# AdaLN block on eight cores: feed-forward weights summed and quantized inside the attention, int32 turns, loaded diagonal matrices

## The chip, the cores and the metric

The kernel runs on all 8 NeuronCores of one Trainium2 chip, one batch row of 4096 tokens to a core, with no exchange between them. The time is device microseconds of the slowest core, a median over runs.

## What is computed

For each batch row: x plus a gated attention-like mixer, then plus a gated feed-forward block with ternary weights.

```
h = layernorm(x)*(1+ca)+sa
z = conv4(h @ in_proj_w)                  # causal, depthwise, 2080 channels
p_w = exp(clip(scale*s_raw)) * time_weight
phi = x_val[..., None] * theta            # 4 angles per channel
num_re, num_im, den = cumsum(p_w*poly*cos(phi)), cumsum(p_w*poly*sin(phi)), cumsum(p_w)
y = rmsnorm(num/den) @ [W_re; W_im];  x = x + ga * (y*silu(x_gate) @ out_proj_w)
h = layernorm(x)*(1+cb)+sb
bitlinear(x, w, b): xq = int8-like rounding of rmsnorm(x) per row
                    wq = clip(round(w/mean|w|), -1, 1)*mean|w|;   xq @ wq.T + b
x = x + gb * bitlinear(gelu(bitlinear(h, w1, b1)), w2, b2)
```

w1 and w2 have 4096 x 1024 elements each. The scale of each is the mean of its absolute values, so nothing of a weight can be rounded before all of it has been read once.

## The kernel before

Each engine runs a program of its own, written out by hand with semaphores. There are four stages: setup (`setup_*`, the modulation rows from wmod), attention (`a_*`), weight stage (`wq_*`), feed-forward (`b_*`).

**Attention.** 8 blocks t of 512 tokens, each with 8 channel groups oc of 128 channels: 64 groups G. All five engines step through the same loop over g, each with its own offset: iteration g makes the products z of group g+3, gate and phi of g+2, the sines of g+1 and the scan of g.
- ScalarE in iteration g: `aa_sincos(g+1)` (Abs into tb, sine, cosine), `aa_gate(g+2)`, `aa_phi(g+2)` (four products theta x cv, pol, then tb = phi + MAGIC, which rounds), `aa_z(g+3)` (zv, cv, zg out of psum), sums for the layernorm in two of eight iterations, `aa_sq(g)`.
- VectorE: `av_r(g+1)` (L592, phi minus its rounding, 2048 columns), `av_conv(g+2)` (L600, three steps), `av_scan(g)` (product, pair sum, scan of 2063 columns, even columns), the tail of the block before, `av_poly`, `av_yg`.
- TensorE: `ap_w(g-1)` (psYa, then psQ, which needs the squares), `ap_gc(g+2)` (gate convolution: four products with diagonal matrices dg), `ap_rp`, `ap_z`, `ap_zg`; in iterations oc 1 to 4 also the tail of block t-1 (`ap_sr`, `ap_o`), in oc 5 the transposes of the next block.
- GpSimd: `ag_diag(g+3)` (L489, makes the four 128x128 diagonals from the identity), `ag_halo(g+3)` (four copies of three columns), `ag_carry(g)`.
- SyncE: loads of x and of the residual rows xr, stores to xmid.

In iterations oc 3 and 4 the residual is added: eight half tiles through two buffers xr, each loaded, added to psX (L668) and stored to xmid, before the buffer's next load.

**Weight stage.** When all of xmid is stored, SyncE loads w1 and w2 in 32 pieces of 128x2048 f32 into two buffers wst. ScalarE casts each to bf16 into w1q or w2q (L1083), VectorE sums its absolute values (L1093). A product with ones adds over the partitions. VectorE rounds and clips w1q in the same loop as it sums w2 (L1113 to L1119). Then ScalarE scales and shifts w2q by 192 (L1088), VectorE shifts back, clips and multiplies by the gate gb (L1124 to L1130). 192 is added in bf16, where it rounds to whole numbers.

**Feed-forward.** 32 units of 128 tokens. TensorE: w1 products of unit u+1 into psH (L1444), w2 products of unit u into psO (L1459). The activations are quantized by VectorE and transposed by DMA (q1h to q1f, q2h to q2f).

## Time and profile before

| | |
|---|---|
| median of 3 runs | 2868.02 us (2865.97 to 2869.09) |
| the profiled execution | 2873.26 us |
| its span, slowest core (core 6) | 2871.7 us; the cores 2848.1 to 2871.7 |
| busy: PE, DVE, ACT, POOL | 2114.7, 2037.6, 1675.1, 993.0 us |
| mean granted TensorE clock | 0.859 |
| last xmid store landed, first weight load | 1753.27 us |
| first product on w2q | 2000.47 us |

Times in the trace count from the start of the span. The difference between the profiled execution's time and its span is 1.5 us.

### The profile page before, as it was taken

The numbers are of one execution on the slowest core, as the hardware profiler recorded it, in microseconds if no ns is written. First come the engines' busy times: TensorE is split into PE (matmuls) and PEld (weight loads), VectorE is DVE, ScalarE is ACT, GpSimd is POOL, SyncE is SP. The second block draws the span as 40 slices with busy tenths as digits, with TensorE's granted clock in tenths as the row PEclk, the third lists the DMA queues.
The fourth block names the chain that finished last, engine by engine and source line by source line (L and its number), as shares of the span: only waits on it lengthen the run. The fifth ranks groups of instructions, "written<-read, shape, count | busy, mean of one in ns | idle before, by whom it ended". The sixth has DMA issues, their size and how long they took to land.

```text
span 2871.7 us, 30458 instructions; the slowest of 8 cores (2848.1 to 2871.7 us)
## 1 busy us (share of the span) xinstructions
PE 2114.7 (74%) x8344; PEld 912.6 (32%) x8490; DVE 2037.6 (71%) x2153; ACT 1675.1 (58%) x1742; POOL 993.0 (35%) x1498
## 2 busy tenths in 40 slices
PE   5836677677676786777767851014999999999998
PEld 0212233233233332333333320001444444444443
DVE  0238687787786877877778752788777777777774
ACT  0048898787886987978879741462333333333332
POOL 0015363262251632624425300003444444444441
PEclk8868788788788898888888965556999999999999
DMA  9710101202002011020010106741333333233332
GB/s 249 259 33 1 31 8 30 60 1 79 11 1 81 9 30 60 0 81 9 10 50 1 54 16 196 240 147 23 96 70 96 88 82 96 70 96 83 86 89 56
DMA packets 212167, 199.34 MB, mean 69 GB/s; under 512 B 171880, under 2 KB 172009, under 8 KB 207774
## 3 DMA queue, kind: packets, MB, share of 16 engines
q1 hardware_dynamic: 208942, 185.98, 23.3%
q0 software_dynamic: 3056, 11.40, 1.7%
q8 instruction: 70, 1.15, 0.2%
q14 instruction: 99, 0.81, 0.1%
HBM read 127.41 MB, written 33.57 MB: 56 GB/s over the span
## 4 chain that ended last, share of the span: by engine, by line
PE 49%; ACT 16%; DVE 10%; DMA 8%; issue 7%; DVEq 4%; ACTq 3%; SPq 2%; POOL 1%; POOLq 0%
PE psO L1459 15%; PE psH L1444 15%; PE psZg L901 5%; PE psQ L932 5%; DMA xmid<-xr 3%; ACT sq L798 3%; DVE So L634 2%; PE psZv L882 2%; DMA wst<-w1T 2%; PE psR L283 2%; PE psZg L893 2%; ACT phi L778 2%; ACT hbf L725 1%; DVEq L1115 1%; ACT sq L795 1%
## 5 line engine op out<-in xcount | busy, mean ns | idle before, releaser
L1444 PE MATMUL psH<-w1q,q1f 128*128 128x512 bf16 x2007 | 451.0, 383 | 63.8 <-ACTq L1420 33.3
L1459 PE MATMUL psO<-w2q,q2f 128*128 128x512 bf16 x2007 | 447.3, 380 | 9.4 <-DMA q2f<-q2h 7.3
L1418 ACT ACTIVATE h_act<-psH 128x1024 bf16<-128x1024 f32 x128 | 131.0, 1023 | 533.7 <-DVEq L1340 528.9
L489 POOL TENSOR_SCALAR dg<-identb,wcv_sb 128x128 f32<-128x128 bf16 x256 | 424.0, 1671 | 39.7 <-DVEq L417 23.2
L932 PE MATMUL psQ<-sq,gs_sb 128*32 128x512 bf16 x512 | 200.9, 563 | 235.1 <-ACT sq L798 235.1
L478 POOL COPY zv<-halo 128x3 f32<-128x3 f32 x64 | 65.9, 1029 | 840.2 <-ACT zg L752 840.2
L1444 PEld LDWEIGHTS psH<-w1q,q1f 128*128 128x128 bf16 x2048 | 201.5, 98 | 308.2 <-issue 70.5
L634 DVE TENSOR_TENSOR_SCAN So<-mask,psm 128x2063 bf16<-128x2063 bf16 x64 | 285.3, 4458 | 9.0
L1459 PEld LDWEIGHTS psO<-w2q,q2f 128*128 128x128 bf16 x2048 | 201.0, 98 | 250.8 <-issue 11.0
L901 PE MATMUL psZg<-zg,dg 128*128 128x512 f32 x512 | 263.8, 661 | 13.7 <-POOLq L482 13.7
L1336 DVE SCALAR_TENSOR_TENSOR psH<-psH,cB,b1B 128x1024 f32<-128x1024 f32 x128 | 165.1, 1290 | 35.8 <-PE psH L1444 26.7
L600 DVE SCALAR_TENSOR_TENSOR cv<-zv,wcv_sb,cv 128x512 f32<-128x512 f32 x192 | 144.6, 753 | 45.3 <-POOLq L482 35.3
L1344 DVE TENSOR_REDUCE cB<-h_act 128x1 f32<-128x1024 bf16 x128 | 156.1, 1220 | 24.5 <-issue 24.5
L764 ACT ACTIVATE tb<-phi 128x2048 f32<-128x2048 f32 x64 | 121.8, 1904 | 84.7 <-DVE phi L592 84.7
L932 PEld LDWEIGHTS psQ<-sq,gs_sb 128*32 128x32 bf16 x512 | 60.5, 127 | 345.1 <-issue 334.6
L778 ACT ACTIVATE phi<-cv,th_sb 128x512 f32<-128x512 f32 x256 | 162.9, 709 | 0.0
L767 ACT ACTIVATE SC<-phi 128x2048 bf16<-128x2048 f32 x64 | 122.0, 1907 | 64.3 <-PE psQ L932 64.1
L623 DVE TENSOR_TENSOR SC<-SC,g_bf 128x4096 bf16<-128x4096 bf16 x64 | 146.7, 2293 | 15.4 <-issue 15.4
L901 PEld LDWEIGHTS psZg<-zg,dg 128*128 128x128 f32 x512 | 104.6, 217 | 164.8 <-issue 164.8
L592 DVE SCALAR_TENSOR_TENSOR phi<-tb,phi 128x2048 f32<-128x2048 f32 x64 | 146.0, 2282 | 2.4 <-issue 1.6
L1167 POOL TENSOR_SCALAR cB<-cB 128x1 f32<-128x1 f32 x192 | 135.6, 706 | 33.8 <-issue 33.8
L1421 ACT ACTIVATE junk<-h_act 128x1024 bf16<-128x1024 bf16 x128 | 135.3, 1057 | 13.8 <-issue 1.1
(182 smaller groups left out, 3624.4 us busy)
## 6 DMA issues: line engine op xcount, KB each, us to landing
wmh<-wmod SPq DMA_DIRECT2D x16, 1536.0 KB, 25.2
x_sb<-x SPq DMA_DIRECT2D x32, 512.0 KB, 6.8
xr<-x SPq DMA_DIRECT2D x64, 256.0 KB, 3.3
xmid<-xr SPq DMA_DIRECT2D x64, 256.0 KB, 3.5
wst<-w1T SPq DMA_DIRECT2D x16, 1024.0 KB, 6.4
wst<-w2T SPq DMA_DIRECT2D x16, 1024.0 KB, 5.2
x_sb<-xmid SPq DMA_DIRECT2D x32, 512.0 KB, 3.3
out<-x_sb SPq DMA_DIRECT2D x32, 512.0 KB, 3.0
```

The lines of the kernel that those rows point to most:

```text
L489: i = e.tensor_scalar(out=dg_sb[G % 2][:, d * 128:(d + 1) * 128], in0=ident[:], scalar1=wcv_sb[:, (8 + oc) * 4 + d: (8 + oc) * 4 + d + 1], ...
L592: e.scalar_tensor_tensor(out=phi[b][:], in0=tb[:], scalar=MAGIC, in1=phi[b][:], op0=ALU.subtract, op1=ALU.subtract).then_inc(v_r, 1)
L600: e.scalar_tensor_tensor(out=two(cv_sb[b][:]), in0=dei(zv_sb[b][:, d:d + T]), scalar=wcv_sb[:, oc * 4 + d:oc * 4 + d + 1], in1=two(cv_sb[b ...
L623: e.tensor_tensor(out=sc, in0=sc, in1=g_bf[b][:].unsqueeze(1).broadcast_to([128, 8, T]), op=ALU.mult)
L634: e.tensor_tensor_scan(out=So[b][:, 0:8 * SL - 1], data0=mask[:, 1:8 * SL], data1=psm[:, 1:8 * SL], initial=0.0, op0=ALU.mult, op1=ALU.add)
L778: e.activation(out=phi[b][:, m * T:(m + 1) * T], in_=cv_sb[b][:], func=AF.Copy, scale=col(th_sb, oc * 4 + m))
L901: i = e.matmul(psZg[:], dg_sb[G % 2][:, d * 128:(d + 1) * 128], zg_sb[G % 2][:, d:d + T], start=(d == 0), stop=(d == 3))
L932: i = e.matmul(psQ[0:K, :], gs_sb[:, oc * K:(oc + 1) * K], sq[:, k * T:(k + 1) * T], start=(oc == 0 and k == 0), stop=(oc == 7 and k == 7))
L1336: e.scalar_tensor_tensor(out=slot(u, p), in0=slot(u, p), scalar=col(cB[u % 4], 13), in1=b1B[:, p * D:(p + 1) * D], op0=ALU.mult, op1=ALU.add)
L1344: e.reduce_max(out=col(cB[u % 4], 28 + p), in_=h_act[:, p * D:(p + 1) * D], axis=AX, apply_absolute_value=True)
L1444: i = e.matmul(ph, q1f[:, fc * 128:(fc + 1) * 128], w1q[:, fc * FF + n0:fc * FF + n0 + 512], start=(fc == 0), stop=(fc == 7))
L1459: i = e.matmul(ph, q2f[:, fc * 128:(fc + 1) * 128], w2q[:, fc * D + nn * 512:fc * D + (nn + 1) * 512], start=(fc == 0), stop=(fc == 31))
```

## The change

Five parts:

1. **Sums of the weights (groups 0 to 31).** GpSimd loads pieces of 128x1024 f32 into two buffers wstg, two per group. ScalarE takes Abs with accumulation of both between the sines and the gate (`aa_wsum`). VectorE, TensorE and VectorE make the two scales in iterations 32 and 33.
2. **Quantization (groups 34 to 63).** GpSimd loads the 64 pieces again; per piece two tensor_scalar operations (scale and min 1; max -1 and plus 192, out to bf16) and a store to the DRAM tensor wqd (`ag_wquant`). 64 pieces in 30 iterations, so two or three in each.
3. **Weight stage.** It is gone. ScalarE's queue loads w1q in four pieces and w2q in four from wqd. VectorE subtracts 192 from w1q between its steps of unit 0; ScalarE subtracts it from w2q after unit 0, VectorE multiplies w2q by gb. b_vector, b_scalar and bp_w1/bp_w2 have waits for these.
4. **int32 turns.** `aa_phi` writes theta x cv as int32, which rounds; `av_r` computes theta x cv minus that in four operations of 512 columns. The MAGIC pass and tb are gone; Abs is taken in place, after the sine. phi has one buffer in place of two. The sine and the scan wait for p_wm (psYa products) and a_sq in place of p_w (psQ products).
5. **Diagonal matrices** come by DMA from the input gdiag (256 KB a group, SyncE's queue) in place of GpSimd's four operations.

GpSimd's carry now stands ahead of its halo copies.

```diff
-            phi = [sb(f"phi{i}", (128, MM_ * T), F32, SA) for i in range(2)]
-            tb = sb("tb", (128, MM_ * T), F32, SA)
+            phi = sb("phi", (128, MM_ * T), F32, SA)
...
+            wstg = [sb(f"wstg{i}", (128, D), F32, SA) for i in range(2)]
+            wout_q = [sb(f"wout_q{i}", (128, D), BF16, SA) for i in range(2)]
...
+            def a_diag(e, G):
+                if G >= 2:
+                    e.wait_ge(p_gc, G - 1)
+                e.dma_start(out=dg_sb[G % 2][:],
+                            in_=ap["gdiag"][:, (G % 8) * 512:(G % 8 + 1) * 512]) \
+                    .then_inc(d_dg[G % 2], 16)
...
+            def ag_wquant(e, c):
+                n = 64 + c
+                st, o = wstg[n % 2], wout_q[c % 2]
+                e.wait_ge(d_wl[n % 2], 16 * (n // 2 + 1))
+                e.tensor_scalar(out=st[:], in0=st[:], scalar1=col(smallc, 1 + 2 * (c // 32)),
+                                scalar2=1.0, op0=ALU.mult, op1=ALU.min)
+                e.drain()
+                if c >= 2:
+                    e.wait_ge(d_wo_q[c % 2], 16 * (c // 2))
+                e.tensor_scalar(out=o[:], in0=st[:], scalar1=-1.0, scalar2=192.0,
+                                op0=ALU.max, op1=ALU.add)
+                e.drain()
+                e.dma_start(out=wqd[:, c * D:(c + 1) * D], in_=o[:]) \
+                    .then_inc(d_wo_q[c % 2], 16)
+                if n + 2 < 128:
+                    ag_wload(e, n + 2)
...
+            def ag_weights(e, g):
+                if 0 <= g < NSUM:
+                    for c in range(64 * g // NSUM, 64 * (g + 1) // NSUM):
+                        e.wait_ge(a_wsum, c + 1)
+                        ag_wload(e, c + 2)
+                k = g - NSUM - 2
+                if k == 0:
+                    e.wait_ge(v_wsc, 1)
+                if 0 <= k < NQ:
+                    for c in range(64 * k // NQ, 64 * (k + 1) // NQ):
+                        ag_wquant(e, c)
...
+            def aa_wsum(e, g):
+                if 0 <= g < NSUM:
+                    for c in range(64 * g // NSUM, 64 * (g + 1) // NSUM):
+                        e.wait_ge(d_wl[c % 2], 16 * (c // 2 + 1))
+                        e.activation(out=wstg[c % 2][:], in_=wstg[c % 2][:], func=AF.Abs,
+                                     accum_out=col(wqc, 4 + c))
+                        e.drain().then_inc(a_wsum, 1)
...
-                e.scalar_tensor_tensor(out=phi[b][:], in0=tb[:], scalar=MAGIC,
-                                       in1=phi[b][:], op0=ALU.subtract,
-                                       op1=ALU.subtract).then_inc(v_r, 1)
+                for m in range(MM_):
+                    i = e.scalar_tensor_tensor(out=phi[:, m * T:(m + 1) * T],
+                                               in0=cv_sb[b][:],
+                                               scalar=col(th_sb, oc * 4 + m),
+                                               in1=phi[:, m * T:(m + 1) * T].bitcast(I32),
+                                               op0=ALU.mult, op1=ALU.subtract)
+                i.then_inc(v_r, 1)
...
-                e.activation(out=tb[:], in_=phi[b][:], func=AF.Abs)
                 if G >= 2:
-                    e.wait_ge(p_w, G - 1)
-                e.activation(out=SC[b][:, MM_ * T:], in_=phi[b][:], func=AF.Sin,
-                             scale=-TWOPI)
-                e.drain()
-                e.activation(out=SC[b][:, 0:MM_ * T], in_=tb[:], func=AF.Sin,
+                    e.wait_ge(p_wm, G - 1)
+                    e.wait_ge(a_sq, G - 1)
+                e.activation(out=SC[b][:, MM_ * T:], in_=phi[:], func=AF.Sin,
+                             scale=TWOPI)
+                e.drain()
+                e.activation(out=phi[:], in_=phi[:], func=AF.Abs)
+                e.drain()
+                e.activation(out=SC[b][:, 0:MM_ * T], in_=phi[:], func=AF.Sin,
...
+            def wq_scalar(e):
                 e.wait_ge(v_res, 8 * NT)
                 e.wait_ge(d_st[0], 64 * NT)
                 e.wait_ge(d_st[1], 64 * NT)
+                e.wait_ge(g_car, NG)
+                e.wait_ge(d_wo_q[0], 16 * 32)
+                e.wait_ge(d_wo_q[1], 16 * 32)
+                e.wait_ge(d_rB, 32)
+                e.wait_ge(d_m[0], 16)
+                w1v = w1q[:].rearrange("p (f n) -> p f n", f=8)
+                w1d = wqd[:, 0:8 * FF].rearrange("p (f n) -> p f n", f=8)
+                for p in range(4):
+                    e.dma_start(out=w1v[:, :, p * D:(p + 1) * D],
+                                in_=w1d[:, :, p * D:(p + 1) * D]).then_inc(d_w1[p], 16)
+                for p in range(4):
+                    e.dma_start(out=w2q[:, p * 8 * D:(p + 1) * 8 * D],
+                                in_=wqd[:, 8 * FF + p * 8 * D:8 * FF + (p + 1) * 8 * D]) \
+                        .then_inc(d_w2[p], 16)
...
+                    if i == 0:
+                        wq_vector2(e)
```

**ScalarE, one iteration of the attention, first half.** Before (block 3; sines of one group, gate and phi of the next, z of the one after, squares of the first):

```order
L764 ACTIVATE tb<-phi 128x2048
L767 ACTIVATE SC<-phi 128x2048
L770 ACTIVATE SC<-tb,halfpi 128x2048
L758 ACTIVATE gate<-psZg,cbv_sb 128x512
L778 ACTIVATE phi<-cv,th_sb 128x512 x4
L782 ACTIVATE pol<-cv,w 128x512
L785 ACTIVATE tb<-phi 128x2048
L745 COPY zv<-psZv 128x512
L746 ACTIVATE cv<-psZv,cbv_sb,wcv_sb 128x512
L752 COPY zg<-psZg 128x512
L795 ACTIVATE sq<-So 128x8x256
L798 ACTIVATE sq<-SC 128x8x256
```

and the same iteration of the change:

```order
L870 ACTIVATE SC<-phi 128x2048
L873 ACTIVATE phi<-phi 128x2048
L875 ACTIVATE SC<-phi,halfpi 128x2048
L566 ACTIVATE wstg,wqc<-wstg 128x1024 x2
L861 ACTIVATE gate<-psZg,cbv_sb 128x512
L883 ACTIVATE phi<-cv,th_sb 128x512 x4
L888 ACTIVATE pol<-cv,w 128x512
L848 COPY zv<-psZv 128x512
L849 ACTIVATE cv<-psZv,cbv_sb,wcv_sb 128x512
L855 COPY zg<-psZg 128x512
L898 ACTIVATE sq<-So 128x8x256
L901 ACTIVATE sq<-SC 128x8x256
```

One pass of 2048 columns (L785) is gone, Abs has moved behind the first sine, and two sums of 1024 columns stand ahead of the gate.

**GpSimd, one iteration of the attention, second half.** Before:

```order
L489 TENSOR_SCALAR dg<-identb,wcv_sb 128x128 x4
L478 COPY zv<-halo 128x3
L478 COPY zg<-halo 128x3
L481 COPY halo<-zv 128x3
L481 COPY halo<-zg 128x3
L499 COPY car<-So 128x8
L502 COPY psm<-car 128x8
```

and of the change (L537 and L542 are the two operations on a piece, L545 its store, L531 the load of a later piece):

```order
L513 COPY car<-So 128x8
L516 COPY psm<-car 128x8
L504 COPY zv<-halo 128x3
L504 COPY zg<-halo 128x3
L507 COPY halo<-zv 128x3
L507 COPY halo<-zg 128x3
L537 TENSOR_SCALAR wstg<-wstg,smallc 128x1024
L542 TENSOR_SCALAR wout_q<-wstg 128x1024
L545 DMA wqd<-wout_q 128x1024
L531 DMA wstg<-w2T 128x1024
L537 TENSOR_SCALAR wstg<-wstg,smallc 128x1024
L542 TENSOR_SCALAR wout_q<-wstg 128x1024
```

Four operations of 128 columns have given way to four (in some iterations six) of 1024 columns with their DMAs; they stand behind the halo copies and ahead of the next carry.

**ScalarE, from the attention into the feed-forward part.** Before:

```order
L816 ACTIVATE sr_sb<-sr_sb 32x512
L1083 ACTIVATE w1q<-wst 128x2048 x16
L1083 ACTIVATE w2q<-wst 128x2048 x16
L1088 ACTIVATE w2q<-w2q,smallc 128x2048 x16
L1410 ACTIVATE junk,cB<-hln 128x1024
L1418 ACTIVATE h_act<-psH 128x1024
```

and of the change:

```order
L919 ACTIVATE sr_sb<-sr_sb 32x512
L1167 DMA w1q<-wqd 128x8x1024 x4
L1170 DMA w2q<-wqd 128x8192 x4
L1465 ACTIVATE junk,cB<-hln 128x1024
L1473 ACTIVATE h_act<-psH 128x1024
L1476 ACTIVATE junk,cB<-h_act 128x1024
...
L1476 ACTIVATE junk,cB<-h_act 128x1024
L1188 ACTIVATE w2q<-w2q 128x2048 x16
L1473 ACTIVATE h_act<-psH 128x1024
```

48 passes have become 16, and these stand behind the gelu of unit 0 and ahead of that of unit 1; the eight loads stand ahead of unit 0's square.

## Rows read from the trace of the kernel before

**Rows 1.** Windows: busy us (x instructions) of each engine, granted clock, DMA share, GB/s

```profile
core 6: us, PE busy (x) PEld busy (x) DVE busy (x) ACT busy (x) POOL busy (x), PEclk, DMA share, GB/s
...
1200.00:1400.00 200.00, 146.78 (x538) 63.79 (x544) 158.57 (x141) 167.70 (x161) 82.79 (x90) 0.85 0.10 32
...
1756.00:1900.00 144.00, 0.58 (x2) 0.50 (x2) 99.32 (x78) 59.21 (x31) 1.00 (x2) 0.50 0.76 254
```

**Rows 2.** Timelines by engine, 1753 to 2014 us: start, duration, engine, line

```profile
1753.27 72.20 SPq L1077 DMA_DIRECT2D wst<-w1T  x16
...
1907.48 30.40 ACT L1088 ACTIVATE w2q<-w2q,smallc 128x2048 bf16<-128x2048 bf16 x16 [5.51 <-DVEq L1108]
...
1919.67 0.69 DVE L1127 TENSOR_SCALAR w2q<-w2q 128x2048 bf16<-128x2048 bf16 x1
1920.44 1.29 DVE L1130 TENSOR_TENSOR w2q<-w2q,gb_bf 128x1024 bf16<-128x1024 bf16 x2
...
2000.47 13.98 PE L1459 MATMUL psO<-w2q,q2f 128*128 128x512 bf16 x62
```

**Rows 3.** Timeline of ScalarE, 1094 to 1282 us

```profile
1094.01 1.91 ACT L764 ACTIVATE tb<-phi 128x2048 f32<-128x2048 f32 x1 [8.62 <-DVE phi L592]
...
1149.06 1.91 ACT L767 ACTIVATE SC<-phi 128x2048 bf16<-128x2048 f32 x1 [1.95 <-PE psQ L932]
...
1157.14 1.91 ACT L785 ACTIVATE tb<-phi 128x2048 f32<-128x2048 f32 x1
...
1220.48 1.07 ACT L713 ACTIVATE xnbf<-x_sb 128x1024 bf16<-128x1024 f32 x1
...
1223.07 1.06 ACT L713 ACTIVATE xnbf<-x_sb 128x1024 bf16<-128x1024 f32 x1 [0.21 <-issue]
...
1281.65 1.91 ACT L764 ACTIVATE tb<-phi 128x2048 f32<-128x2048 f32 x1 [6.95 <-DVE phi L592]
```

**Rows 4.** Timeline of VectorE, 1116 to 1253 us

```profile
1116.54 2.37 DVE L557 SCALAR_TENSOR_TENSOR cs<-zs,wcv_sb,cs 32x512 f32<-32x512 f32 x3 [8.03 <-ACT cs L736]
...
1141.29 2.28 DVE L592 SCALAR_TENSOR_TENSOR phi<-tb,phi 128x2048 f32<-128x2048 f32 x1
1144.33 2.40 DVE L600 SCALAR_TENSOR_TENSOR cv<-zv,wcv_sb,cv 128x512 f32<-128x512 f32 x3 [0.76 <-POOLq L482]
...
1159.61 2.28 DVE L592 SCALAR_TENSOR_TENSOR phi<-tb,phi 128x2048 f32<-128x2048 f32 x1
...
1224.48 2.51 DVE L600 SCALAR_TENSOR_TENSOR cv<-zv,wcv_sb,cv 128x512 f32<-128x512 f32 x3
...
1252.62 0.69 DVE L668 TENSOR_TENSOR xr<-xr,psX 128x512 f32<-128x512 f32 x1 [3.33 <-DMA xr<-x]
```

**Rows 5.** Timelines of GpSimd and VectorE: diagonals, x + b2, a scan, two quantizations

```profile
1164.57 9.38 POOL L489 TENSOR_SCALAR dg<-identb,wcv_sb 128x128 f32<-128x128 bf16 x4 [0.26 <-issue]
...
1248.19 2.34 POOL L489 TENSOR_SCALAR dg<-identb,wcv_sb 128x128 f32<-128x128 bf16 x4 [0.26 <-issue]
...
1915.31 2.34 POOL L1186 TENSOR_TENSOR x_sb<-x_sb,b2gbB 128x1024 f32<-128x1024 f32 x1 [1.62 <-DVEq L1316]
...
1982.06 0.19 POOL L1202 TENSOR_TENSOR cB<-cB 128x2 f32<-128x2 f32 x1 [0.24 <-issue]
...
1169.09 4.46 DVE L634 TENSOR_TENSOR_SCAN So<-mask,psm 128x2063 bf16<-128x2063 bf16 x1
...
1917.24 0.96 DVE L1326 TENSOR_SCALAR q1h<-hln,cB 128x1024 f16<-128x1024 f32 x1
...
1979.95 0.75 DVE L1326 TENSOR_SCALAR q1h<-hln,cB 128x1024 f16<-128x1024 f32 x1
```

**Rows 6.** DMA issues (KB each, us to landing), a window, and SyncE's timeline at the start

```profile
x_sb<-xmid SPq DMA_DIRECT2D x32, 512.0 KB, 3.3
...
sbB<-rowsd POOLq DMA_DIRECT2D x1, 512.0 KB, 10.8
...
20.00:50.00 30.00, 22.15 (x44) 3.74 (x43) 0.00 (x0) 0.00 (x0) 0.00 (x0) 0.89 1.01 265
...
8.29 5.72 SPq L165 DMA_DIRECT2D th_sb<-th_all  x1
```

More of the change, by code:

```diff
@@ new lines, in av_wscale @@
+            def av_wscale(e):
+                e.wait_ge(p_wsum, 1)
+                e.tensor_scalar(out=wqc[:, 2:4], in0=psRp[:, 0:2],
+                                scalar1=1.0 / (FF * D), scalar2=1e-5,
+                                op0=ALU.mult, op1=ALU.max)
+                e.drain()
+                for wi in range(2):
+                    e.reciprocal(out=col(smallc, 2 * wi + 1), in_=col(wqc, 2 + wi))
+                    e.tensor_scalar(out=col(smallc, 2 * wi), in0=col(wqc, 2 + wi),
+                                    scalar1=1.0 / 127.0, scalar2=None, op0=ALU.mult)
+                e.drain().then_inc(v_wsc, 1)
@@ new lines, in wq_scalar2 @@
+            def wq_scalar2(e):
+                for p in range(4):
+                    e.wait_ge(d_w2[p], 16)
+                    for k in range(4):
+                        w = w2q[:, (4 * p + k) * 2048:(4 * p + k + 1) * 2048]
+                        i = e.activation(out=w, in_=w, func=AF.Copy, bias=-192.0)
+                    i.then_inc(a_w2, 1)
+            def wq_vector2(e):
+                for p in range(4):
+                    e.wait_ge(a_w2, p + 1)
+                    for k in range(8):
+                        w = w2q[:, (8 * p + k) * D:(8 * p + k + 1) * D]
+                        i = e.tensor_tensor(out=w, in0=w, in1=gb_bf[:], op=ALU.mult)
+                    i.then_inc(v_w2, 1)
```

253 lines of the change are left out of this document (111 added, 142 removed).

## The prediction

> **What bounds the kernel now.** I read the stretches first: how busy each engine is in the attention, in the gap after it, and in the feed-forward part [rows 1]. In 200 us of attention no engine is full: ScalarE 168 us, VectorE 159, TensorE 147, GpSimd 83. From 1756 to 1900 us TensorE does 0.58 us of work while the DMA engines are busy 76% of the time and VectorE 99 of 144 us. This is the weight stage. SyncE issues its first load at 1753.27; the first product that reads w2q starts at 2000.47, and from there TensorE has no gap [rows 2]. So 247.2 us lie between the attention and the steady feed-forward part, whose length I take as unchanged.
>
> Then the chain and the timelines of the attention, which runs eight channel groups per block of 512 rows. ScalarE starts the same instruction (L764) at 1094.01 and at 1281.65, so a block takes 187.6 us, 23.5 per group [rows 3]. In a plain group ScalarE is the tight engine: it waits only for TensorE's psQ products before the first sine, 1.95 us [rows 3], in four of the eight groups of a block, so 1.0 us a group. VectorE is close behind: from phi at 1141.29 to phi at 1159.61 is 18.3 us, with 0.76 us of waiting for GpSimd's halo copies in it [rows 4]. So ScalarE has to lose much before VectorE holds it, and VectorE can lose little.
>
> **The weight stage.** Removed behind the attention: 33.6 MB of f32 loads, 32 reductions, 32 casts, and the rounding passes. What is left: 16.8 MB of bf16 weights. At the best sustained load rate in the trace, 265 GB/s [rows 6], that is 63 us. I lay it out from 1753.27 as zero. The weight loads are issued by ScalarE after two broadcast rows have landed; those took 10.8 us before [rows 6], so about 12. Then a 2.1 MB piece lands every 8 us: the four w1 pieces at 20, 28, 36, 44, the four w2 pieces at 52, 60, 68, 76, plus 4 us for the x rows and b1 that share the engines. VectorE's subtraction takes eight 1024-wide instructions, half of 0.69 each [rows 2], 2.8 us a piece, so the fourth w1 piece is usable at 51, its products end at 55, and gelu, squares and maxima of unit 0 end near 59. ScalarE's subtraction on w2q is 16 instructions of the kind that took 30.4 us for 16 [rows 2], 7.6 a piece; the last piece lands at 80 and is done at 88. VectorE's multiplication by the gate took 1.29 us for two [rows 2], so 5.2 a piece: 93. Behind it on VectorE stand the statistics of unit 2 and the first psH evacuation of unit 1, for which ScalarE's gelu and TensorE's fourth w1 product of unit 1 wait: 1.5 + 1.3 + 1.0 + 3.5 gives about 101 for the first psO. I add 4 for DMA transposes that share the engines with the weights: **105 in place of 247, a gain of 142 us**. Bounds: 95 (hidden broadcasts), 150 (third rival).
>
> **ScalarE and VectorE in every group.** ScalarE loses the rounding pass over tb, 1.91 us (L785) [rows 3]. It also loses most of the psQ wait: the sine now waits for p_wm, whose products stand ahead of psQ, and for its own squares. Two drains more around Abs cost about 0.2. That is 1.91 + 1.0 - 0.2 = 2.7 us a group if ScalarE alone decides. VectorE's one phi instruction of 2.28 us becomes four of 512 columns. Three dependent ones with drains take 2.40 [rows 4], so four independent ones lie between 2.3 and 3.2; I take 2.7, +0.4, and expect 0.5 to 0.9 back because halo copies get in after a quarter of phi and `pol` comes earlier. VectorE's floor is then about 17.6 in a plain group that now takes about 19, so it gives back 1.4 us, no more than half of ScalarE's 2.7. The groups with the residual tail are held by a chain of psX products, a store and a reload of xr, where VectorE waits 3.33 us for the load [rows 4], and keep their length.
>
> **First half (32 groups).** ScalarE also sums two pieces: 1024-wide with accumulation, two such start 1220.48 to 1223.07 apart [rows 3], 2.6 us with reads and drains. It stands before the gate and phi, so all of it is on ScalarE's row. 2.6 - 2.7 = -0.1 us a group: nothing. Cover of the loads: they are issued after the halo copies and needed some 9 us later, past the squares and both sines; a 512 KB load that had the engines to itself landed in 3.3 us [rows 6], and this one comes from GpSimd's queue with a second behind it. The diagonals come over SyncE's queue a group ahead; they stand behind the stores of the tail but one group early. I take **0 us, from -10 to +15**.
>
> **Second half (30 groups).** Without any new hold: 1.4 us x 30 = **-43 us** (with the residual groups counted, 11.4 per block of eight). Against it stand 64 pieces of two GpSimd operations of 128x1024, 4.27 operations a group, against four of 128x128 before. This price is not in the trace. Upwards: the diagonals took 0.585 us each where nothing held them (2.34 for four) [rows 5]; if all beyond the 0.2 us start grows with columns, 1024 columns take 3.0 us. Downwards: GpSimd's tensor_tensor of 128x1024 takes 2.34 us reading two tensors, and 0.19 for two columns [rows 5]; 1.05 ns per element read gives 1.27 us for one input. The shape and type are those of tensor_tensor, so I take a value nearer to this: **1.6 us**.
>
> What it costs is decided by VectorE. Four diagonals stretched to 9.38 us beside scan and multiplications, 2.34 alone [rows 5]: GpSimd runs only between VectorE's instructions that read two SBUF tensors. The reverse is also seen: three convolution steps took 2.51 us in place of 2.40 beside diagonals [rows 4], and a VectorE quantization took 0.96 in place of 0.75 while the 2.34 us tensor_tensor still had 0.41 us to run [rows 5]. It got in 0.2 us before GpSimd's end. So an operation of 1.6 us holds VectorE for 1.4 us, less the 0.1 us that lies between its dependent instructions anyway (1919.67 + 0.69 to 1920.44 [rows 2]): 1.3. 4.27 of them are 5.5 us; I take a sixth off for meetings with psum-reading instructions: 4.6 us a group. Two of eight groups hide it: the one with the transposes, where VectorE waits 8.03 us for ScalarE's cs, and the first residual one, where it waits for products and loads [rows 4]; so 4.6 x 6/8 = 3.5 a group, **+104 us over 30**. GpSimd's own work is then 2.1 x (2 x 1.9 + 1.1 of issues) + 2.5 = 13 us plus blocked time, below 23: it keeps up, and carry and halo, behind it on the engine, are on time.
>
> The Trainium skill has the rule in SBUF — State Buffer, section on SBUF's two sides: VectorE with two SBUF inputs and a reading GpSimd instruction take the shared pair exclusively for the whole instruction. By it the term is what I have. The stretch from 0.75 to 0.96 agrees that someone waits, but not for the whole instruction. GPSIMD Engine Reference, section on elementwise accounting, has 769 ns for 512 elements; an estimate by that page would be 1.54 us for 1024 and about 5 us less in the sum.
>
> **Sum.** -142 + 0 - 43 + 104, and +1 for the scale computed between groups 32 and 33: **-80 us**. The profiled execution took 2873.3 us (its span is 2871.7), 5 above the median of 2868.0. 2873 - 80 = 2793, against the median **2788 us**.
>
> **The rivals.**
> (1) Slower. GpSimd's two operations run at the diagonals' pace, 3.0 us: each holds VectorE 2.7, x 4.27 x 5/6 = 9.6 a group, in six of eight, and 3 more per block in the other two: 7.6 x 30 = +228. Sum -142 - 43 + 228 + 1 = +44, some 2912. It decides above about 2.5 us an operation, where the term reaches 184. For it: 0.585 us for only 128 columns. Against: tensor_tensor with twice the reads takes 2.34. 17%.
> (2) GpSimd never holds VectorE: the reads run ahead into a buffer. For it: a scan at 1169.09 kept its 4.46 us [rows 5] in the middle of four diagonals that ran from 1164.57 to 1173.95. Then -184: 2684. Against: the 0.96 row. 15%.
> (3) The weights land late. SyncE stood 5.72 us at one 16 KB load while larger ones filled its queue [rows 6]. If ScalarE stands so at its eight issues, its square for unit 0 waits behind them, and w1 products start after 60; with transposes crawling beside the weights the stretch is 150: 2833. 13%.
> (4) The rest, 5%: GpSimd late with halo copies, or loads of the sums late, no change or slower.
>
> **How the numbers follow.** My forecast, operations of 1.3 to 2.2 us, has 50%: 2750 to 2845. With both faster rivals' ends and the slow one's lower part, 8 in 10 is 2670 to 2895. About 0.2% can be told from no change. Faster: forecast 50, rival (2) 15, rival (3) 13, and 1 of rival (1) = 79%; same 3; slower 18.
>
> **What would show it.** GpSimd's tensor_scalar lines: mean duration, and start-to-start. VectorE's conv, SC and scan lines longer, or more idle ahead of them, from group 34 on and not before it. Block length in the first half about 187, in the second about 203 (176 by rival 2, above 230 by rival 1). No psQ wait ahead of the sine. First psO about 105 us after the last xmid store. I am wrong if the second half is shorter than the first, if GpSimd waits for nothing, or if the weight stage exceeds 150.

## The result, and the profile after

The changed kernel took 2955.84 us (median of 4 runs, the lowest 2953.23) against 2868.56 for the kernel before on the same chip: a ratio of 1.030, 95% interval 1.028 to 1.032. It is 3% slower, where 80 us less were forecast, and outside the range of 2670 to 2895. The profiled execution has a span of 2952.1 us on its slowest core, before 2871.7.

Windows of the kernel after (columns as in [rows 1]): second half of the attention, and the stretch behind it.

```profile
core 2: us, PE busy (x) PEld busy (x) DVE busy (x) ACT busy (x) POOL busy (x), PEclk, DMA share, GB/s
...
1200.00:1400.00 200.00, 134.92 (x461) 57.74 (x460) 144.28 (x139) 122.88 (x130) 152.56 (x95) 0.79 0.32 97
1951.00:2081.00 130.00, 40.30 (x128) 15.13 (x129) 65.13 (x110) 44.35 (x37) 26.11 (x51) 0.62 0.57 178
...
```

Against [rows 1] ScalarE falls from 168 to 123 us in 200 and GpSimd rises from 83 to 153: in the second half the engine that was the idlest is the busiest, and all others wait. Its busy time is 76% of the stretch; its timeline shows what the rest is. One group of two pieces, kernel after (start, duration, engine, line, operation, idle time before it):

```profile
1497.84 4.21 POOL L537 TENSOR_SCALAR wstg<-wstg,smallc 128x1024 f32<-128x1024 f32 x1 [0.28 <-issue]
1502.27 4.57 POOL L542 TENSOR_SCALAR wout_q<-wstg 128x1024 bf16<-128x1024 f32 x1 [0.22 <-issue]
1507.40 0.62 POOL L545 DMA_DIRECT2D wqd<-wout_q  x1 [0.56 <-issue]
1508.02 0.54 POOL L531 DMA_DIRECT2D wstg<-w2T  x1
1508.59 4.91 POOL L537 TENSOR_SCALAR wstg<-wstg,smallc 128x1024 f32<-128x1024 f32 x1
1513.90 3.64 POOL L542 TENSOR_SCALAR wout_q<-wstg 128x1024 bf16<-128x1024 f32 x1 [0.40 <-issue]
1518.10 0.60 POOL L545 DMA_DIRECT2D wqd<-wout_q  x1 [0.57 <-issue]
1518.71 0.54 POOL L531 DMA_DIRECT2D wstg<-w2T  x1
1519.23 0.33 POOL L513 COPY car<-So 128x8 bf16<-128x8 bf16 x1
1523.25 0.22 POOL L516 COPY psm<-car 128x8 bf16<-128x8 bf16 x1 [3.69 <-issue]
...
1525.10 4.20 POOL L537 TENSOR_SCALAR wstg<-wstg,smallc 128x1024 f32<-128x1024 f32 x1 [0.28 <-issue]
```

The period is 1525.10 - 1497.84 = 27.3 us, and no wait in it is for another engine. Four operations take 17.3 us. The rest is issues and, between the two carry copies, 3.69 us in which only a drain stands (there GpSimd waits for its own earlier work). Over 1200 to 1750 us GpSimd idles 76.3 us so ahead of `psm` L516, and the waits of all engines are a chain that starts at its halo copies (waiting instruction, releaser, us in total, times, longest):

```profile
...
PE psZg L1005 <- POOLq L508: 118.2, 16, 13.6
DVE cv L698 <- POOLq L508: 106.8, 16, 15.4
ACT gate L861 <- PE psZg L1005: 106.4, 15, 16.0
POOL psm L516 <- issue: 76.3, 18, 7.1
ACT SC L870 <- DVE phi L687: 67.0, 12, 13.1
```

In [rows 4] the convolution waited 0.76 us for the same copies. Its neighbour on VectorE, in the same group as above:

```profile
1497.71 3.10 DVE L698 SCALAR_TENSOR_TENSOR cv<-zv,wcv_sb,cv 128x512 f32<-128x512 f32 x3 [14.97 <-POOLq L508]
...
1505.53 4.46 DVE L732 TENSOR_TENSOR_SCAN So<-mask,psm 128x2063 bf16<-128x2063 bf16 x1 [0.21 <-issue]
```

The three convolution steps took 2.40 us before and 3.10 beside a 4.2 us operation of GpSimd; the scan keeps its 4.46 here [rows 5]. How long GpSimd holds VectorE in all is seen in a plain group, from scan to scan, of the kernel after, and then in the same group of experiment e1 below, where GpSimd's operations are short (columns as in [rows 1]):

```profile
1414.00:1441.20 27.20, 15.86 (x52) 6.90 (x50) 18.50 (x14) 15.04 (x15) 20.65 (x15) 0.81 0.23 67
```

```profile
1359.03:1377.86 18.83, 13.73 (x52) 5.93 (x50) 16.19 (x15) 14.51 (x14) 9.04 (x14) 0.91 0.33 99
```

VectorE's instructions take 18.50 us in place of 16.19: four operations of GpSimd hold it for 2.3 us. Its idle time is the larger part, 8.7 us of 27.2. It waits for copies that take 0.19 us each: 15 us in the group above, 6.7 on average over the 16 waits from 1200 to 1750.

The stretch behind the attention is 133.1 us from the first x load (1948.03) to the first psO (2081.14), against 247.2 [rows 2]. TensorE in it, kernel after:

```profile
1997.97 5.21 PE L1503 MATMUL psH<-w1q,q1f 128*128 128x512 bf16 x16 [64.53 <-DMA q1f<-q1h]
2007.77 5.30 PE L1503 MATMUL psH<-w1q,q1f 128*128 128x512 bf16 x16 [4.58 <-DVE w1q L1178]
...
2075.71 5.59 PE L1503 MATMUL psH<-w1q,q1f 128*128 128x512 bf16 x16 [19.19 <-ACTq L1475]
2081.14 4.05 PE L1518 MATMUL psO<-w2q,q2f 128*128 128x512 bf16 x18
```

ScalarE in it, then VectorE:

```profile
1961.78 17.73 ACTq L1167 DMA_DIRECT2D w1q<-wqd  x4
1979.82 12.15 ACTq L1170 DMA_DIRECT2D w2q<-wqd  x4
...
2037.39 28.91 ACT L1188 ACTIVATE w2q<-w2q 128x2048 bf16<-128x2048 bf16 x16 [0.15 <-issue]
```

```profile
1961.75 1.28 DVE L1355 SCALAR_TENSOR_TENSOR hln<-x_sb,cB,cb1B 128x1024 f32<-128x1024 f32 x1 [7.72 <-DMA cb1B<-rowsd]
1976.63 1.28 DVE L1359 SCALAR_TENSOR_TENSOR hln<-hln,cB,sbB 128x1024 f32<-128x1024 f32 x1 [13.60 <-POOLq L1225]
```

The weights are not late: in the DMA view a piece of either matrix lands some 24 us after its issue. What is late is unit 0, by three waits: 13.6 us for GpSimd, which waits for b1 and two rows before its first square root; 16.1 us for the transpose of q1 beside the weights, 3.1 for the next one; and 9.8 us per w1 piece (1997.97 to 2007.77, and so on to the fourth), since the subtraction on piece p+1 stands behind the evacuation of piece p on VectorE. Then ScalarE's 28.9 us on w2q start only when unit 0 is through.

**Where the 80 us are.** I cut the execution at the 33rd scan (L634 before, L732 after), at the last issue of an xmid store, and at the first psO. The columns of the table are used for all experiments below. "Blocks" are means over 8 groups, scan to scan, of blocks 2 to 4 and of blocks 6 and 7; "second" is from scan 33 to the last store; "stretch" from there to the first psO. What follows psO is 870.7 to 871.2 us in the kernels where it is undisturbed.

```
kernel                   blocks 2-4  blocks 6-7  to scan 33  second  stretch   span
before                        192.3       187.3       981.6   767.6    251.3  2871.7
after                         196.9       236.7       995.4   949.0    136.7  2952.1
e1_short_ops                  197.0       194.5       992.0   789.2    145.8  2798.1
e2_half_pieces                194.8       203.5       989.1   834.5    144.8  2839.4
e3_sync_issues                195.9       218.5       992.5   886.4    140.8  2890.7
e4_turns_diagonals            178.8       179.0       926.9   736.6    250.1  2784.3
e6_late_issues                196.9       216.1       994.0   869.5    141.1  2875.7
e7_scalar_rounds              196.8       200.6       988.0   827.6    149.2  2835.9
e8_ffn_start                  197.8       237.0       993.9   944.1    121.8  2930.6
e9_scalar_and_start           196.9       203.2       992.3   837.8    104.0  2839.5
e10_schedule                  197.2       197.8       997.9   816.7    109.5  2794.9
e11_one_pool_op               197.0       200.6       991.1   840.2    139.1       -
e12_cast_in_dram              184.2       181.1       942.4   747.4    205.6  2766.3
```

After against before: +13.8 to scan 33, +181.4 in the second half, -114.6 in the stretch, -0.2 behind it: +80.4, the difference of the spans. These are the slowest cores, and the cores of one execution differ by up to 19 us in the first half. By the medians of the eight cores the three terms are +20.7, +177.0 and -110.2; for e4 against before they are -44.1 and -33.2 where the table has -54.7 and -31.0. The profiled execution of e11 ran at a lower granted clock (0.80 to 0.81 over the span) than the others, so its span is left out; that of e9 lost 34 us behind psO.

### The profile page after: what moved, and what is told of

The parts are those of the page before. It is cut to its first block, busy times and chain, and to the rows that moved or that the text cites. A ratio compares the mean times of both kernels' runs of the same rounds, so it can differ in the third digit from the quotient of the medians.

```text
span 2952.1 us, 31276 instructions; the slowest of 8 cores (2930.9 to 2952.1 us)
## 1 busy us (share of the span) xinstructions
PE 2192.9 (74%) x8488; PEld 935.6 (32%) x8488; DVE 2005.0 (68%) x2264; ACT 1572.6 (53%) x1774; POOL 1172.8 (40%) x1561
## 3 DMA queue, kind: packets, MB, share of 16 engines
q1 hardware_dynamic: 211646, 169.27, 20.7%
q0 software_dynamic: 26576, 95.24, 10.8%
## 4 chain that ended last, share of the span: by engine, by line
PE 38%; ACT 15%; POOLq 13%; issue 10%; DVE 7%; DMA 7%; POOL 6%; SPq 2%; DVEq 1%; ACTq 1%
PE psO L1518 15%; PE psH L1503 15%; POOLq L544 7%; POOL wstg L537 4%; POOLq L539 4%; DMA xmid<-xr 3%; PE psR L286 2%; ACT phi L883 2%; ACT SC L875 2%; ACT wstg L566 2%; DVE phi L687 2%; ACT phi L873 2%; ACT SC L870 2%; DVE So L732 2%; DMA xr<-x 1%
## 5 line engine op out<-in xcount | busy, mean ns | idle before, releaser
L1473 ACT ACTIVATE h_act<-psH 128x1024 bf16<-128x1024 f32 x128 | 131.1, 1024 | 547.1 <-DVEq L1385 542.4
L1005 PE MATMUL psZg<-zg,dg 128*128 128x512 f32 x512 | 300.0, 739 | 161.4 <-POOLq L508 161.4
L732 DVE TENSOR_TENSOR_SCAN So<-mask,psm 128x2063 bf16<-128x2063 bf16 x64 | 290.1, 4533 | 13.2 <-issue 13.1
L1037 PE MATMUL psQ<-sq,gs_sb 128*32 128x512 bf16 x512 | 176.4, 507 | 150.2 <-ACT sq L901 149.9
L537 POOL TENSOR_SCALAR wstg<-wstg,smallc 128x1024 f32<-128x1024 f32 x64 | 279.8, 4371 | 9.5 <-issue 8.4
L542 POOL TENSOR_SCALAR wout_q<-wstg 128x1024 bf16<-128x1024 f32 x64 | 268.2, 4190 | 27.6 <-issue 27.6
L698 DVE SCALAR_TENSOR_TENSOR cv<-zv,wcv_sb,cv 128x512 f32<-128x512 f32 x192 | 160.7, 837 | 144.2 <-POOLq L508 134.0
L513 POOL COPY car<-So 128x8 bf16<-128x8 bf16 x64 | 53.7, 839 | 502.7 <-DVEq L735 502.7
L687 DVE SCALAR_TENSOR_TENSOR phi<-cv,th_sb,phi 128x512 f32<-128x512 f32 x256 | 178.7, 759 | 2.1 <-issue 2.1
L883 ACT ACTIVATE phi<-cv,th_sb 128x512 int32<-128x512 f32 x256 | 163.0, 710 | 0.0
L898 ACT ACTIVATE sq<-So 128x2048 bf16<-128x2048 bf16 x64 | 122.4, 1912 | 40.7 <-DVEq L735 37.5
L1027 PE MATMUL psYa<-SC,bd_sb 128*128 128x256 bf16 x512 | 82.6, 316 | 81.7 <-DVE SC L736 81.5
```

Source lines behind the costliest of these rows:

```text
L537: e.tensor_scalar(out=st[:], in0=st[:], scalar1=col(smallc, 1 + 2 * (c // 32)), scalar2=1.0, op0=ALU.mult, op1=ALU.min)
L542: e.tensor_scalar(out=o[:], in0=st[:], scalar1=-1.0, scalar2=192.0, op0=ALU.max, op1=ALU.add)
L687: i = e.scalar_tensor_tensor(out=phi[:, m * T:(m + 1) * T], in0=cv_sb[b][:], scalar=col(th_sb, oc * 4 + m), in1=phi[:, m * T:(m + 1) * T]. ...
L732: e.tensor_tensor_scan(out=So[b][:, 0:8 * SL - 1], data0=mask[:, 1:8 * SL], data1=psm[:, 1:8 * SL], initial=0.0, op0=ALU.mult, op1=ALU.add)
L883: i = e.activation(out=phi[:, m * T:(m + 1) * T].bitcast(I32), in_=cv_sb[b][:], func=AF.Copy, scale=col(th_sb, oc * 4 + m))
L1005: i = e.matmul(psZg[:], dg_sb[G % 2][:, d * 128:(d + 1) * 128], zg_sb[G % 2][:, d:d + T], start=(d == 0), stop=(d == 3))
```

## The experiments

**e1, e2: what of the second half are the operations?**

```
e1:  nn = D if c < 2 else 128        # both operations on [:, 0:nn]
e2:  if c % 2 == 0:                  # both operations left out for odd pieces
```

> The changed kernel with GpSimd's two quantization operations of the second half on 128 columns of a piece in place of 1024 (seven eighths of each weight row are not quantized; only pieces 0 and 1 are whole). Loads, stores and waits stay. Theory A (the operations, 3.6 to 4.4 us each, fill GpSimd, and the halo and carry copies queued behind them come late): the second half falls back to about the length of the first, some 190 us per block, and the kernel takes 2720 to 2790. Rival C (the 64 loads and stores through GpSimd's queue, and the idle stretch of 4 us that follows a DMA issue between the two carry copies, cost the time): it stays above 2880.

> The changed kernel with the two operations left out for every odd piece (they are loaded and stored unquantized). Tells a full queue from a held VectorE. Theory A (GpSimd is the full engine): with some 9 us less of own work a group it is no longer full, and nearly all of the loss of the second half goes, not half of it: 2740 to 2780. Rival B (each operation holds VectorE or lengthens its work by a fixed amount): half of the loss in blocks 5 to 8, some 226 us against an unheld second half, stays: 2830 to 2860.

e1: ratio to before 0.974 (0.971 to 0.976), 2792.0 in its best run, 2 us above A's range. The second half is 160 us shorter than in the changed kernel, with all loads and stores still there. Rival C falls. e2: ratio 0.990 (0.987 to 0.993), 2842.7 us. This is what rival B gave and not what I had written for A: half of the operations gone takes 114.5 us, and 45.3 over e1 remain. Its trace says why both readings were too simple. GpSimd in a group of e2, where the second piece has no operations:

```profile
1194.42 0.53 POOL L531 DMA_DIRECT2D wstg<-w1T  x1
1194.94 0.26 POOL L513 COPY car<-So 128x8 bf16<-128x8 bf16 x1
1200.21 0.22 POOL L516 COPY psm<-car 128x8 bf16<-128x8 bf16 x1 [5.01 <-issue]
...
1201.85 4.20 POOL L538 TENSOR_SCALAR wstg<-wstg,smallc 128x1024 f32<-128x1024 f32 x1 [0.28 <-issue]
```

The idle stretch between the carry copies is there with nothing queued before it but issues, 5.0 us long. VectorE still waits for the halo copies (19.9 us from 1200 to 1400), in a kernel whose GpSimd has time left. What such a stretch costs is for e6 to say.

**e3, e6: the issues.** In e3 SyncE issues the second half's stores and loads. In e6 GpSimd does, but one piece later, right ahead of a long operation:

```
e3:  e.drain().then_inc(g_wq, 1)       # GpSimd; SyncE: wait g_wq, store, load
e6:  if c: ag_wmove(e, c - 1)          # store of c-1 and load of c+1, then the
     e.wait_ge(d_wl[n % 2], ...)       # two operations of piece c
```

> The changed kernel, its whole computation kept; in the second half SyncE issues the stores of the quantized pieces and the next loads, GpSimd only computes. Theory A with a second part (a DMA issue on GpSimd costs 0.6 + 0.54 us and delays the copies behind it by about 4 us): GpSimd gets 6 us a group back of 27, so the second half is 120 to 180 us shorter: 2780 to 2840. If the 4 us gap is no cost of the issues, about 1.2 us a piece: 2880 to 2930. Rival: SyncE's queue delays the xr loads and diagonals behind its waits for GpSimd, and nothing is won: 2940 or more.

> The changed kernel, its whole computation kept; GpSimd issues a piece's store and the next load not behind that piece but right ahead of the next piece's first operation, in the next group where it is the last, so that no drain but that of a 3.6 us operation stands behind an issue. Theory A with its second part: the idle stretch of 4 us between the carry copies goes, a plain group of two pieces falls from 27.2 to 23 us or a little less, and the kernel to 2840 to 2870. If the stretch is not of the issues, it moves elsewhere: 2940 to 2956.

e6: ratio 1.002 (1.001 to 1.004), second half 79.5 us shorter, plain groups some 22 to 24 us in place of 27.2. Its best run took 2873.1 us, 3 above the range. So 80 of the 181 us hang on the drains behind issues. This does not add to the 160 of e1: an engine that is not full can wait at a drain and lose little. The carry copies of e6:

```profile
1451.66 3.63 POOL L550 TENSOR_SCALAR wout_q<-wstg 128x1024 bf16<-128x1024 f32 x1 [0.40 <-issue]
1455.49 0.19 POOL L513 COPY car<-So 128x8 bf16<-128x8 bf16 x1 [0.19 <-issue]
1455.81 0.22 POOL L516 COPY psm<-car 128x8 bf16<-128x8 bf16 x1
```

They are 0.3 us apart, where they were 4.0. e3 missed its 2780 to 2840: ratio 1.008 (1.005 to 1.011). Its plain groups do fall to 21.7 us, but one residual group of a block goes to 41.7, since diagonals and xr loads stand behind SyncE's waits for GpSimd (TensorE waits 14.4 us for dg from 1200 to 1400): theory and rival both held, in different groups. Its times, 2886 to 2898 us, lie in the range written for a gap that is no cost of the issues. e6 speaks against that reading, and so the delay in SyncE's queue has used up the rest of the gain; no run has the one without the other.

**e5: the disputed prices by themselves.**

```
for _ in range(3):                      # per form, behind the last unit
    e.tensor_scalar(out=Y, in0=X, scalar1=col(smallc, 1), scalar2=1.0,
                    op0=ALU.mult, op1=ALU.min)
    e.drain()
```

> The changed kernel, whole, with rows added behind its last unit, where all engines are idle: GpSimd's operations one at a time with a drain behind each (the two quantization forms, one with a single operation, 512 and 128 columns, tensor_tensor, copies; then DMA issues of 512 KB, of 128x8 and of 1x1024 elements, each followed by a copy, a drain and a copy); then VectorE alone, both together, and GpSimd's tensor_tensor beside VectorE. Theory A: the quantization forms take 3.6 to 3.7 us alone, so what was priced wrong is the operation and not its meeting with VectorE; 512 columns half; a drain behind a DMA issue waits 4 to 5 us whatever the size of the load (if it waits for descriptors that GpSimd writes, it is shorter for one row; if it waits for the data, shorter for 128x8). Beside VectorE's bf16 products GpSimd's tensor_scalar grows by under a fifth. Rival B (exclusive port): alone 1.6 to 2.4 us, and beside VectorE each waits for the other's whole instruction.

GpSimd alone, in the order in which the forms were expected: two operations, two with bf16 out, one, two on 512 and on 128 columns, tensor_tensor (x3), and the three issues with what follows them.

```profile
2968.91 3.71 POOL L1290 TENSOR_SCALAR w1q<-w1q,smallc 128x1024 f32<-128x1024 f32 x1 [0.16 <-issue]
...
2980.44 3.63 POOL L1294 TENSOR_SCALAR w1q<-w1q 128x1024 bf16<-128x1024 f32 x1 [0.15 <-issue]
...
2990.94 2.77 POOL L1298 TENSOR_SCALAR w1q<-w1q 128x1024 f32<-128x1024 f32 x1 [0.15 <-issue]
...
2999.15 1.92 POOL L1301 TENSOR_SCALAR w1q<-w1q 128x512 f32<-128x512 f32 x1 [0.44 <-issue]
...
3004.08 0.64 POOL L1305 TENSOR_SCALAR w1q<-w1q 128x128 f32<-128x128 f32 x1 [0.15 <-issue]
...
3005.66 7.30 POOL L1309 TENSOR_TENSOR w1q<-w1q 128x1024 f32<-128x1024 f32 x3
...
3020.57 0.62 POOL L1320 DMA_DIRECT2D w1q<-w2T  x1 [0.58 <-issue]
...
3025.00 0.19 POOL L1323 COPY w1q<-w1q 128x8 f32<-128x8 f32 x1 [3.60 <-issue]
...
3027.95 0.19 POOL L1323 COPY w1q<-w1q 128x8 f32<-128x8 f32 x1 [1.40 <-issue]
...
3030.72 0.19 POOL L1323 COPY w1q<-w1q 128x8 f32<-128x8 f32 x1 [1.24 <-issue]
```

The operations take 3.6 to 3.7 us with every other engine idle. A second arithmetic operation in the instruction costs 0.9 of it (3.71 against 2.77). The idle stretches behind the issues are 3.6 us for 512 KB and 1.2 to 1.4 for the two of 4 KB. They follow the landing, not the number of rows (128 rows in the first two): from issue to landing the DMA view of e5 has

```profile
w1q<-w2T POOLq DMA_DIRECT2D x1, 512.0 KB, 4.3
w1q<-w2T POOLq DMA_DIRECT2D x2, 4.0 KB, 1.9
```

and the drain behind the large one ends 4.35 us after its issue. So a drain on GpSimd waits for the data of the transfers issued ahead of it. That it waits 4 to 5 us whatever the size, as theory A had it, was wrong. VectorE's bf16 products of 1024 columns alone (x4), beside 3.7 us tensor_scalar operations (x16), and beside GpSimd's tensor_tensor (x4):

```profile
3031.19 2.99 DVE L1528 TENSOR_TENSOR w1q<-w1q 128x1024 bf16<-128x1024 bf16 x4 [73.48 <-POOLq L1326]
...
3041.56 15.35 DVE L1528 TENSOR_TENSOR w1q<-w1q 128x1024 bf16<-128x1024 bf16 x16 [0.17 <-issue]
...
3109.09 8.93 DVE L1528 TENSOR_TENSOR w1q<-w1q 128x1024 bf16<-128x1024 bf16 x4 [14.21 <-POOLq L1332]
```

Alone one takes 0.69 us. Beside tensor_scalar each fourth takes 1.45 to 1.50 and the others 0.69: one hold of 0.8 us in each 3.86 us of GpSimd. GpSimd's tensor_scalar takes 3.70 to 4.19 us beside them, under a fifth more, as A had it. Beside tensor_tensor each but the first takes 2.67, a whole instruction of GpSimd. Theory A holds for the price and B for tensor_tensor alone.

**e4: the turns and the diagonals without the weights.** The kernel before with changes 4 and 5 of the list above.

> The kernel before with only the int32 turns and the loaded diagonal matrices; the weights stay in their stage of 247 us. The prediction's term: 11.4 us less per block of eight groups in all eight blocks, 90 us: 2778. My reading of the first half of the changed kernel (763.4 us against 750.8 with two sums a group of 2.6 us on ScalarE): the turns win less than 1 us a group, so 2800 to 2850. Rival: the sums cost only half of 2.6, the turns win nothing: 2868.

Ratio 0.972 (0.969 to 0.975), 2785.9 us in its best run and a profiled span of 2784.3: -54.7 us to scan 33 and -31.0 in the second half. The two plainest groups of a block are 17.3 us each in place of 17.6 to 19.0, and the halo copies are hardly waited for any more (0.6 us a block, 3.8 before). Two parts of the change, without the third, win 80 to 87 us. My reading that less than 1 us a group is won was wrong: it is 1.7 in the first half (1.4 by the medians), and the sums hide it. What of it are the turns and what the diagonals, no run tells. From e4 to the changed kernel the first half grows by 995.4 - 926.9 = 68.5 us for 64 sums, 1.07 us each. That this is as long as the instruction is in part chance: the two plainest groups grow by 1.6 to 2.1 us for their two sums, while in the groups with the residual tail VectorE also waits longer for the xr loads (34.0 us from 400 us to scan 33, against 23.6 in e4).

**e7, e11: the rounding by other means.** e7: ScalarE rounds and VectorE clips the bf16, GpSimd only issues. e11: one GpSimd operation a piece, issues moved, VectorE clips.

```
e7   e.activation(out=wout_q[c % 2][:], in_=wstg[c % 2][:], func=AF.Copy,
                  scale=col(smallc, 1 + 2 * (c // 32)), bias=192.0)
e11  e.tensor_scalar(out=wout_q[c % 2][:], in0=wstg[c % 2][:], scalar1=...,
                     scalar2=192.0, op0=ALU.mult, op1=ALU.add)
both e.tensor_scalar(out=o[:], in0=o[:], scalar1=191.0, scalar2=193.0,
                     op0=ALU.max, op1=ALU.min)             # VectorE
```

> The changed kernel, its whole computation kept, with the two quantization operations taken off GpSimd: ScalarE writes w times scale plus 192 as bf16, two pieces a group over 32 groups, where the sums stand in the first half, VectorE clips the bf16 to 191 and 193 behind its scan, GpSimd only issues. Theory A: every group is as in the first half plus VectorE's 0.4 us a piece, so blocks of 195 to 205 us against 207 to 238, and 2790 to 2830. Rival (loads and stores beside the attention cost the time whoever computes): above 2880.

> The changed kernel, its whole computation kept, with one GpSimd operation a piece (times scale, plus 192, as bf16) in place of two, its stores issued a group later and its loads ahead of an operation, and VectorE clipping the bf16; the feed-forward part is as changed. GpSimd then has some 13 us of work in a group. Theory A (GpSimd was late because full): it is on time, VectorE pays 0.8 us of hold and 0.5 of clip a piece, so blocks of 195 to 205 and 2820 to 2860. Rival B (a held VectorE pays for each operation's whole length): two operations of 3.6 cost 7 us a group, blocks of 230, 2950.

e7: ratio 0.991 (0.988 to 0.993), blocks as expected, 2837.4 us in its best run, 7 over the range, with a stretch of 149.2. e11: ratio 0.990 (0.987 to 0.992), 2840.4 us in its best run, as theory A had it. With half of the operations and no drain behind a fresh issue GpSimd is as good a place as ScalarE; rival B's 2950 is far off.

**e8, e9, e10: the start of the feed-forward part, and the schedule.** e8 moves the w1 loads to SyncE ahead of the first transpose, the subtractions ahead of unit 0, and GpSimd's wait for b1 behind its first square root. e9 adds e7, exact values from VectorE (no subtraction left) and rows issued by SyncE. e10 adds `(3, 3, 3, 0, 0, 1, 3, 3)[g % 8]` pieces a group and two more staging buffers.

> The changed kernel, its whole computation kept, with another start of the feed-forward part: SyncE issues the w1 loads ahead of the first transpose and the w2 loads behind it, all four subtractions on w1 stand ahead of unit 0, and GpSimd waits for b1 only behind its first square root. Theory: the attention is unchanged; first psO comes 100 to 110 us after the last xmid store in place of 133, so 2920 to 2935. Rival (the loads themselves set the length of the stretch): 2945 to 2956.

> The whole computation. As e7_scalar_rounds (ScalarE rounds, VectorE clips, two pieces a group), but VectorE's clip is two bf16 operations that leave exact -1, 0 and 1, so that no subtraction stands in the feed-forward part; SyncE issues the two rows, then w1 and w2 with the first transpose between the second and third w1 piece; GpSimd's two issues stand behind its first square root. Theory: attention as e7 (1819 us to the first x load) plus at most 5; stretch from there to the first psO 85 to 105 us in place of 146; total 2785 to 2805. Rival (the loads of 16.8 MB beside the transposes set the length of the stretch whatever their order): stretch 120 to 130, 2815 to 2825.

> The whole computation. As e9_scalar_and_start, with four staging buffers and no pieces in the two groups with the residual tail: 3 pieces in each of five groups of a block and 1 in the one with the transposes. In e7 VectorE waited 16.5 us a block for the xr loads, 6.4 in e4_turns_diagonals without weight traffic. Theory: 5 to 8 us a block come back, 40 to 60 in all: 2730 to 2760. Rival (plain groups grow by a third sum of 1.05 us as much as the residual ones shrink): within 10 us of e9.

e8: ratio 1.026 (1.022 to 1.030); 118.9 us from the first x load to the first psO, 14 less, half of what I expected. GpSimd in e8, then SyncE:

```profile
1946.83 0.23 POOL L1218 TENSOR_SCALAR cB<-cB 128x1 f32<-128x1 f32 x1 [2.88 <-DVEq L1348]
1968.86 0.19 POOL L1198 TENSOR_SCALAR cB<-cB 128x1 int32<-128x1 int32 x1 [21.79 <-issue]
```

```profile
1942.77 34.42 SPq L1164 DMA_DIRECT2D w1q<-wqd  x4
1977.28 13.56 SPq L1293 DMA_TRANSPOSE q1f<-q1h  x1
```

I had moved GpSimd's wait for b1, and the drain behind its five issues waits for them all the same, 21.79 us. It is the mechanism of e5 at another place. SyncE stands 34.4 us at the four w1 issues, and the transpose is issued only behind them, at 1977.28. e9 takes the row issues off GpSimd: 100.5 us from the first x load, within the 85 to 105 expected; 2806.3 us in its best run, 1 over the range, ratio 0.982 (0.975 to 0.989). Its attention missed: the first x load comes at 1833.6 us, 14.6 behind e7's, where at most 5 were expected; the second clip on VectorE may be why, but no run has it alone. e10: ratio 0.974 (0.971 to 0.977), 2796.3 in its best run, 10 below e9's and far above 2730 to 2760, so the rival won: residual groups get shorter by 12.6 us a block (26.4 + 26.0 against 32.4 + 32.6 in block 7), and the other groups give more than half of it back (the block is 5.4 us shorter on the mean of blocks 6 and 7).

**e12: only a cast in the attention.**

```
e.dma_start(out=wbf[:, c * D:(c + 1) * D], in_=src).then_inc(d_wb, 16)
# src f32, wbf bf16, both in DRAM; GpSimd, once a group behind ag_halo
```

> The whole computation, with the scale's mean taken over the bf16 weights. e4_turns_diagonals, with the weight work parted in another way: in the attention GpSimd only issues, once a group behind its halo copies, a transfer that reads a 512 KB piece of f32 weights from DRAM and writes it to DRAM as bf16, and no engine computes anything on it; behind the attention SyncE loads 16.8 MB of bf16 straight into w1q and w2q, VectorE and ScalarE each sum every second piece of 2048 columns, and the rounding is that of the kernel before. Theory: what the moved work cost in the attention was the engines' sums and roundings (17 to 20 us a block in e1 and e7 against e4), and hardly the traffic: blocks stay at 177 to 183. In the stretch behind it 16 pieces a half are summed in some 35 us, the loads take 63, and the rounding tail of some 100 us stays: first psO 160 to 180 us after the first load, 2700 to 2730 in all. Rival (64 transfers of 0.77 MB beside the attention hold up the xr loads as in e7): blocks of 190, 2790.

Ratio 0.964 (0.962 to 0.966), 2763.9 in its best run: the fastest of all, 3.6% below before and 6.4% below the changed kernel. Blocks 6 and 7 are 181.1 us, 2.1 over e4. Over the whole attention its casts cost 15.5 + 10.8 = 26.3 us against e4, where e7 costs 61.1 + 91.0 = 152.1. So 768 KB of traffic in each group is nearly free. That the rest of e7's cost are the engines' passes is likely and not shown: e7 also moves more, 1 to 1.5 MB a group. The stretch missed: from the first weight load (1693.53) to the first psO (1895.49) it is 202.0 us in place of 160 to 180, and the total is 34 us above 2730. Behind the weights' landing VectorE still sums w2 and rounds w1, and ScalarE's pass over w2q waits for it:

```profile
1802.62 30.40 ACT L1102 ACTIVATE w2q<-w2q,smallc 128x2048 bf16<-128x2048 bf16 x16 [38.13 <-DVEq L1122]
```

## Why the prediction was wrong, step by step

**The GpSimd operation: the step that failed.** "I take a value nearer to this: 1.6 us", with 3.0 us as the upper bound. It is 3.6 to 3.7 us alone and 4.19 to 4.37 on the mean in the kernel. Both bounds came from rows of other operations. The upper one scaled the diagonals' 0.585 us for 128 columns, with one arithmetic operation [rows 5]; by its own rule that gives 0.2 + 8 x 0.385 = 3.3 us, not 3.0. For one operation this is high enough, since e5 has 2.77. The second arithmetic operation was not priced at all; it is 0.9 us of the 3.7. With it e5 has 0.64 us for 128 columns and 3.3 ns for each further one. The lower bound, to which shape and type led me, leant on tensor_tensor, which with twice the reads takes 2.34: the number of reads is not what sets the time of these two forms. The Trainium skill, GPSIMD Engine Reference, section on elementwise accounting, has 769 ns for 512 elements, as a best case; e5 measured 1.92 us for 512 columns with two operations, so the measurement decides.

**GpSimd's own work of 13 us, with which it keeps up: failed with it.** It filled all 27.3 us of a plain group: 17.3 for the operations, 3.7 for the drain, the rest issues, gaps and copies. That is where the path went. The rival that came nearest in its total was (1), 2912 us, which had 3.0 us an operation; but its mechanism, VectorE held for 2.7 of them, did not happen. What happened, late halo copies, stood in rival (4) at 5% for all the rest, with no price. So the sign written for rival (1), blocks above 230 us, was seen (236.7) without its mechanism. The other sign, 187 us for a block of the first half, was read from a block of the second: blocks 2 to 4 of the kernel before take 192.3 and of the changed one 196.9.

**The hold of VectorE.** I had 1.3 us of an operation of 1.6, 4.6 us a plain group; e5 has 0.8 of 3.7, and the changed kernel 2.3 us a plain group (18.50 against 16.19). The Trainium skill's rule in SBUF — State Buffer, section on SBUF's two sides, is that the port pair which VectorE and GpSimd share is locked for the whole instruction. The trace agrees for tensor_tensor (2.67 us in place of 0.69) and not for tensor_scalar (one 0.8 us hold in 3.7). So the hold was priced too high, and the term of +104 is still far too low, as it stood for all that the new work costs: against e4 that is 949.0 - 736.6 = 212.4 us in the second half.

**The drain behind an issue: in no step.** I priced the issues at 1.1 us a piece. A drain that comes before the transfer has landed waits for it, 3.7 to 5 us in the groups shown. e6 puts it at 80 us.

**The second half without new work: right in kind.** -43 us forecast, -31.0 in e4; over both halves e4 wins 85.7.

**The first half: the sum close by luck, both terms wrong.** 0 us (-10 to +15) was forecast, +13.8 came on the slowest cores and +20.7 by the medians. The two nearly cancelling terms are -54.7 and +68.5, where 32 groups of -2.7 and +2.6 us would give -86 and +83. I had set both against each other on ScalarE alone; in e4 ScalarE waits for VectorE's phi (19.9 us in block 3, 13.4 before), so ScalarE's saving was not all given to the group. The loads of the sums were in time, as forecast: ScalarE waits for none of them.

**The stretch behind the attention: forecast 105, measured 133.1.** It stayed in the bounds of 95 to 150, and a part of the missing 28 us is of the kind of rival (3): ScalarE stands at its issues for 17.7 and 12.2 us, the transpose takes 16.1. The weights, however, were in time. GpSimd's b1 wait (13.6 us) and the order of VectorE's subtractions, each behind an evacuation (9.8 us a piece, where 2.8 was reckoned), were in no step. How the 28 us part among these, no run shows.

With the measured terms of the table the sum is -114.6 + 13.8 + 181.4 - 0.2 = +80.4.
